# A graph network of four layers on one core: narrower one-hots and sums per tile of sorted edges, and one wide bias matmul

## The chip, the cores and the metric

The kernel runs on one core of one Trainium2 chip. Five instruction streams work side by side: TensorE (PE, matmuls), VectorE (DVE), ScalarE (ACT), GpSimd (POOL, which here only issues indirect DMAs) and SyncE (SP, which issues plain DMAs). They meet at semaphores. The metric is the device time of one execution in microseconds (us), lower is better. The kernel before takes 6858.94 us (median of 3 runs, 6856.23 to 6865.17).

## The reference

There are N = 100,000 nodes with 128 float32 features and E = 50,000 edges with the lists `src` and `dst`, sorted by `dst`. Four layers follow one another, each of the form x = x + layer(relu(layernorm(x))); everything of a layer needs the whole result of the one before it, since edges gather rows from anywhere.

```python
h = relu(layernorm(x))
msg = relu(concat(h[src], h[dst], edge_attr) @ W1 + b1) @ W2 + b2
x = x + segment_sum(msg, src)                              # layer 0 (mlp)
h = relu(layernorm(x))
x = x + segment_sum(edge_weight * h[src], dst) @ W.T + b    # layer 1 (wag)
h = relu(layernorm(x))
# layer 2 (gcn): A = normalised adjacency with self loops
x = x + relu(A @ (relu((A @ h) @ W1 + b1) @ W2) + b2)       # hidden 512; two sums, gc1 and gc2
h = relu(layernorm(x))
x = x + relu(segment_sum(h[src], dst) @ W + b)              # layer 3 (gra)
```

Layer 0 sums by `src`, which is in random order. The others sum by `dst`, which ascends.

## The kernel before

**Turns.** Nodes are handled 512 at a time, in 196 turns (196 x 512 = 100,352 = `NP`, so the last turn holds 160 real nodes, 99,840 to 99,999, and 352 spare rows). Edges are handled 512 at a time in 98 turns; the lists are filled up from 50,000 to 50,176 entries with `PAD_INDEX`, and a few more blocks of it stand behind them. `run` (L85) writes a step for every engine turn by turn, with lags between the engines' parts.

**Prelude.** DVE counts for each turn of nodes how many edges lie below its first node, and from that the place where the window of 384 edges (three tiles of 128, `WINDOW`, `TILES`) of each of the 196 turns begins, rounded down to a block of 16. POOL gathers the blocks, PE turns them round, and `win_src`, `win_dst`, `win_w` hold for each turn the window's indices and weights; `win_key` (L820) is `win_dst` less the turn's first node. One number, `lag_min`, says whether the lists are sorted and whether every window reaches to the end of its turn's edges; `ascends` (L804) is 1 where it is not negative.

**Layer 0** (`mlp_step`) has no choice: per turn of 512 edges POOL issues 8 indirect gathers of 128 rows (L658) and 4 indirect scatters that add 128 rows each to `x1` in DRAM (L670). SP meanwhile loads edge attributes and index rows.

**Two ways for layers 1 to 3.** `passes` (L435) reads `ascends` on every engine and branches once. Both ways compute the same.

- With `ascends` = 1 the *windowed* list runs, four passes over the 196 node turns: `w_x2_step`, `w_gcn_step`, `w_x3_step`, `w_out_step`. Each turn gathers its window's 3 x 128 rows (L703). `one_hot` (L1106) builds for each of the three tiles a 128 x 512 matrix `eq` that is 1 where the edge's key is the node, and PE multiplies rows and `eq` so that the sums of the turn's 512 nodes appear in PSUM, either feature-major (`sumsT` L1627 in w_x2, L1692 in w_out) or node-major (`split_sums`, `sums`). Column q*128 + c of `eq` stands for node 4c + q of the turn (`node_no`, L628). `product_of` (L1619) then does four 128x128 matmuls with the layer's weight, each followed by a 128x128 matmul that adds the bias row.
- With `ascends` = 0 the *batched* list runs, each pass in two parts: a part over the 98 edge turns and then a part over the 196 node turns, each part starting when the one before has landed in DRAM. An edge turn gathers 4 x 128 rows, sums them inside the batch, and adds the sums with 4 indirect scatters (the same lines L658 and L670, through `edge_step`, L650) to an array in DRAM: `wag_step` to `d1`, `plain_edges` of gc1, gc2 and gra to `s2`, `t2` and `s3`. Scatters run 3 turns behind the gathers (`batches`, L708), and each turn's scatters wait until those of the turn before have landed. The node parts are `x2_step`, `gcn_step`, `x3_step`, `out_step`; they load what was summed and finish the layer. Before the first edge part SP writes start values to all rows of `d1` (132 columns) and `s3` (`set_targets`, L551: 2 x 98 DMAs), and the first scatter to `d1` waits for all of them.

In `plain_edges` (L996) DVE does per edge turn t, in this order: wait until all scatters up to turn t-3 have landed, then copy turn t-1's scatter indices (L1003, L1004); set the gather indices of turn t+1 (L1011); then the keys and one-hots of turn t. POOL's order per turn is: 4 gathers of turn t, 4 scatters of turn t-3. In `wag_step` (L928) the next gather indices come first and the wait for the scatters second (L932, L935).

Of the kernel before, what the change touches and what calls it, by code (L numbers as in the profile page):

```python
# [5 lines left out]
F32R = mybir.dt.float32r  # L24
# [13 lines left out]
NR = NP + 512  # L38
PAD_INDEX = N
DW = D + 4  # L40
# [9 lines left out]
assert LIST % BLOCK == 0 and HALF <= 128  # L50
assert E % 2 == 0 and PAD_INDEX < NP


class Turn:

# [13 lines left out]


def i_times(i, k):
    return i if k == 1 else i * k


class Part:

    def __init__(self, count, lag, step):
        self.count, self.lag, self.step = count, lag, step


def run(eng, part, oldest=4):  # L85


    unroll = 4 if part.count == NODE_TURNS else 2
    first = part.lag + oldest
    first += (part.count - first) % unroll  # L90

    def turn(const, i=None):
        def at(k):
            if i is None and not 0 <= const - k < part.count:
                return None
            return Turn(i, const - k, 0 if i is None else unroll)
        part.step(at)

    for c in range(first):
        turn(c)  # L100
    with eng.Fori(0, (part.count - first) // unroll) as i:
        for u in range(unroll):
            turn(first + u, i)
    for c in range(part.count, part.count + part.lag):
        turn(c)


def wait_past(eng, sem, value):
# [3 lines left out]


class Steps:


# [13 lines left out]
    def end(self):  # L130
        assert self.done == self.per_turn, (self.done, self.per_turn)


def build(nc, x, src, dst, ea, ew, m1_w1, m1_b1, m1_w2, m1_b2, l1_w, l1_b, g_w1, g_b1, g_w2, g_b2, l3_w, l3_b, out):
# [11 lines left out]
    with ctx:  # L146
# [13 lines left out]


        ident = sb("ident", [128, 128])
# [3 lines left out]
        lag_col = sb("lag_col", [128, 1])  # L166
        lag_min = sb("lag_min", [1, 1])
        ascends = sb("ascends", [1, 1], I32)
        zero = sb("zero", [128, 8 * D])
# [53 lines left out]


        rows = sb("rows", [128, 2, 8, 128])
# [24 lines left out]
        dout = sb("dout", [128, 2, 4, DW])  # L250


# [40 lines left out]
        class Edge:  # L293


            def __init__(self, tag, norm=True, lead=False):
# [22 lines left out]
        class Flow:  # L319

            def __init__(self, loads, stores, after):
# [13 lines left out]
        class Node(Flow):  # L337


# [17 lines left out]


        class Windowed(Flow):

# [23 lines left out]
        gra_scale_steps = sem("gra_scale_steps")  # L386
        product = sem("window_product")
        bias_rows_zeroed = sem("bias_rows_zeroed")
        win_iotas = sem("window_iotas")
# [45 lines left out]
        def passes(eng, prepare, windowed, batched):  # L435


            eng.wait_ge(flag_ready, 1)
            flag = eng.value_load(ascends[0:1, 0:1], min_val=0, max_val=1)
            with eng.If(flag == 1):  # L440
                for before, part in windowed:
                    before()
                    if part:
                        run(eng, part)
            with eng.Else():
                prepare()
                for before, *parts in batched:
                    before()
                    for part in parts:
                        if part:  # L450
                            run(eng, part)
# [8 lines left out]
        def xn2(t):  # L460

            return xn[:, 4 * t.slot():4 * t.slot() + 4, :]

        def window_lists(buf):

            return buf[0:HALF, :, :].rearrange("g u f -> g (u f)")[:, 0:3 * WINDOW]
# [4 lines left out]
        block = ctx.enter_context(nc.Block())  # L471


        @block.sync
        def _(sp):
# [91 lines left out]
            def node_io(flow, inputs_read, ins, outs, sums=None):  # L567


                def step(at):  # L570
# [45 lines left out]


        @block.gpsimd
        def _(pool):
# [30 lines left out]
            def edge_step(e, of, tiles, rows_read, to, buf, lag, target_set):  # L650


                def step(at):
# [20 lines left out]
            def gather_window_blocks():  # L674


                gate((blocks_out, 64), (window_block_set, 2))
                for h, buf in enumerate((na, nt)):
                    to = buf[0:HALF, :, :].rearrange("g u f -> g (u f)")
                    for j in range(BLOCKS):  # L680
                        pool.indirect_dma_start(to[:, 3 * BLOCK * j:3 * BLOCK * (j + 1)], None,
                                                blocks[:, :, :].rearrange("a j b -> a (j b)"),
                                                bass.IndirectOffsetOnAxis(ap=window_block[:, h, j:j + 1], axis=0))\
                            .then_inc(blocks_in, 16)
# [38 lines left out]
            ])  # L723


        @block.vector
        def _(dve):
# [60 lines left out]
            dve.wait_ge(start_steps, 12)  # L788
            V.tensor_tensor(lag_col[:, :], over_col[:, :], up_col[:, :], ALU.min).then_inc(lag_ready, 1)
            dve.wait_ge(loads, 16 * n_const)  # L790
# [9 lines left out]
            V.tensor_copy(l1wT[:, :], bank[0][:, 0:128]).then_inc(wT_out, 1)  # L800
            dve.wait_ge(lag_psum, 1)
            V.tensor_reduce(lag_min[:, :], bank[7][0:1, 0:128], AX.X, ALU.min).then_inc(tables_f, 1)
            dve.wait_ge(tables_f, 4)
            V.tensor_scalar(ascends[:, :], lag_min[:, :], 0.0, None, ALU.is_ge).then_inc(flag_ready, 1)  # L804


            dve.wait_ge(blocks_in, 2 * BLOCKS * 16)
# [12 lines left out]
            V.tensor_tensor(win_key[:, :, :], win_dst[:, :, :], base_f[:, :, :], ALU.subtract).then_inc(start_steps, 1)  # L820
            dve.wait_ge(start_steps, 13)
            dve.wait_ge(tables, 64)
# [44 lines left out]
            def leaders(steps, t):  # L867


                for s in range(4):  # L870
# [7 lines left out]
                return V.tensor_tensor(sidx[:, t.slot(), :], off2[:, :], key[:, t.slot(), :], ALU.add)  # L878


# [45 lines left out]


            def wag_step(at):  # L928
# [30 lines left out]
            wlead = Steps(dve, wag.dve_lead, 6 + 1)  # L959


# [65 lines left out]


            def gcn_step(at):
# [23 lines left out]


            x3steps = Steps(dve, n_x3.dve, 2)
# [13 lines left out]


            osteps = Steps(dve, n_out.dve, 1)

            def out_step(at):
                t = at(1)
                if t:
# [8 lines left out]
                    osteps.end()  # L1084


# [19 lines left out]
            def one_hot(w, t):  # L1106

                wait_past(dve, w.summed, t.n - 1)
                for s in range(TILES):
                    ins = V.tensor_scalar(eq[:, t.slot(), s, :].bitcast(F32R), node_no[:, :], win(win_key, t)[:, s:s + 1], None, ALU.is_equal)  # L1110
                ins.then_inc(w.eq_ready, 1)
# [131 lines left out]

            x1_whole = lambda: dve.wait_ge(mlp.scattered, 64 * EDGE_TURNS)
            passes(dve, nothing, [
# [9 lines left out]
            ])  # L1255


        @block.scalar
        def _(act):
# [24 lines left out]


            def mlp_step(at):
# [21 lines left out]


            def wag_step(at):  # L1310
# [9 lines left out]
                if at(1):  # L1320
                    sums_out(wag, at(1), bank[1], dout)


# [24 lines left out]


            def gcn_step(at):  # L1350
# [9 lines left out]


            def gra_step(at):
# [7 lines left out]


            def out_step(at):
                t = at(0)
                act.wait_ge(n_out.turned, t.n + 1)
                S.activation(nT[:, t.slot(), :], bank[0][:, :], ACT.Copy).then_inc(n_out.turned_out, 1)


# [70 lines left out]


        @block.tensor  # L1450
        def _(pe):
# [11 lines left out]
            ins.then_inc(counts_psum, 1)  # L1463
            pe.wait_ge(lag_ready, 1)
            T.transpose(bank[7][0:1, 0:128], lag_col[:, :], ident[:, :]).then_inc(lag_psum, 1)
            pe.wait_ge(wT_out, 1)
# [3 lines left out]
            for h, buf in enumerate((nb, no)):  # L1470
                of = window_lists(buf)
                for l in range(3):
                    for s in range(TILES):
                        if n >= 4:
                            pe.wait_ge(win_out, n - 3)
                        T.transpose(bank[n % 4][:, 0:HALF], of[:, WINDOW * l + 128 * s:WINDOW * l + 128 * s + 128], ident[0:HALF, 0:HALF]).then_inc(win_psum, 1)
                        n += 1

            def turn_rows(to, of):
# [13 lines left out]
            def split_sums(to, t, tiles):  # L1493
# [7 lines left out]
                return ins  # L1501


# [35 lines left out]


            def wag_step(at):
# [15 lines left out]
            def plain_sums(e):  # L1557
# [7 lines left out]
                return step  # L1565


# [25 lines left out]


            def gra_step(at):
                t = at(0)
                if t:
# [3 lines left out]
                    batch_sums(bank[6], lambda s: xn[:, s, :], t.slot()).then_inc(gra.summed, 1)  # L1601


# [13 lines left out]


            def product_of(t, weight, bias, done):  # L1619

                for s in range(4):
                    f = slice(128 * s, 128 * s + 128)
                    T.matmul(bank[2 + t.slot()][:, f], nT[:, t.slot(), f], weight[:, :], start=True, stop=False)
                    ins = T.matmul(bank[2 + t.slot()][:, f], ones[:, :].bitcast(F32R), bias_split[:, bias, :].bitcast(F32R), start=False, stop=True)
                ins.then_inc(done, 1)

            def sumsT(w, t, of):  # L1627
                wait_past(pe, w.sums_out, t.n - 1)
                for s in range(TILES):
                    ins = T.matmul(bank[t.slot()][:, :], of[:, s, :], eq[:, t.slot(), s, :], start=(s == 0), stop=(s == TILES - 1))  # L1630
                return ins
# [53 lines left out]
            def w_out_step(at):  # L1685
                t = at(2)
                if t:
                    pe.wait_ge(out_split, t.n + 1)
                    wait_past(pe, w_out.sums_out, t.n - 1)
                    for s in range(TILES):  # L1690
                        for part in (low, high):
                            ins = T.matmul(bank[t.slot()][:, :], part[:, t.slot(), s, :].bitcast(F32R), eq[:, t.slot(), s, :].bitcast(F32R),  # L1692
                                           start=(s == 0 and part is low), stop=(s == TILES - 1 and part is high))
# [23 lines left out]


# [21 lines left out]
```

## Time and profile before

| | |
|---|---|
| median of 3 runs | 6858.94 us |
| the profiled execution, first to last instruction (span) | 6855.1 us |
| instructions | 125,027 |
| busy: PE, DVE, POOL, ACT | 83%, 65%, 57%, 39% of the span |
| bytes moved by DMA | 841.67 MB |
| issues of L658 and L670 (layer 0: 8 and 4 per turn) | 784 and 392 |
| issues of L703 (windowed gathers) | 1176 + 588 + 588 |

The times of the rows below are microseconds from the span's start. A busy share is the mean over a stage; what a stage is worth is read from what each turn in it waits for. L703 is a line of the windowed list alone, and L658 and L670 were issued for layer 0 alone.

### The profile page before, as it was taken

What the parts mean: (1) busy time and instruction counts of PE and PEld (TensorE: products, weight loads), DVE (VectorE), ACT (ScalarE), POOL (GpSimd) and SP (SyncE); (2) the same over time, 40 slices, a digit from 0 to 9 for tenths busy, and PEclk for the clock granted to TensorE, in tenths of its full rate; (3) what the DMA queues carried; (4) which work ended last, traced back from release to release, by engine and by line L of the source; (5) the groups of instructions that cost most, each with busy time, mean ns of one, the idle gap of its engine ahead of it and who ended that gap; (6) DMA issues with size and microseconds to landing.
All of it is one profiled execution on the core that took longest, in us unless ns stands there. A gap on an engine that the chain in (4) does not pass through costs nothing.

```text
span 6855.1 us, 125027 instructions
## 1 busy us (share of the span) xinstructions
PE 5711.8 (83%) x34916; PEld 4488.8 (65%) x34916; DVE 4489.0 (65%) x15852; ACT 2673.0 (39%) x6665; POOL 3876.1 (57%) x3601
## 2 busy tenths in 40 slices
PE   0388888888879999998999999999998777767777
PEld 0255555555556666666888888888887666656666
DVE  7244444444448999998555555555555888878888
ACT  0233333343425666665111111111112333357777
POOL 1578777777775444443333333333333777767776
PEclk9988888888889999999999999999999999999999
DMA  9533333333334555554222222222223777766666
GB/s 214 158 67 64 65 65 65 66 64 66 64 60 151 165 165 166 162 165 154 72 71 72 72 72 72 72 72 72 72 72 111 243 241 245 246 178 181 181 181 171
DMA packets 571153, 841.67 MB, mean 123 GB/s; under 512 B 177676, under 2 KB 255930, under 8 KB 570298
## 3 DMA queue, kind: packets, MB, share of 16 engines
q1 hardware_dynamic: 411846, 557.30, 26.2%
q0 software_dynamic: 158336, 232.35, 16.7%
q10 hardware_dynamic: 915, 51.38, 2.2%
q8 instruction: 24, 0.39, 0.0%
q14 instruction: 32, 0.25, 0.0%
HBM read 555.73 MB, written 336.12 MB: 130 GB/s over the span
## 4 chain that ended last, share of the span: by engine, by line
PE 38%; POOL 18%; DVE 16%; issue 16%; DMA 8%; ACT 2%; DVEq 1%; POOLq 0%; SPq 0%; ACTq 0%
PE bank L1587 10%; PE bank L1592 10%; PE bank L1499 8%; POOL x L670 7%; POOL rows L658 6%; POOL rows L703 4%; DMA rows<-x,wgidx 3%; PE bank L1655 2%; DMA x<-mout,sidx 2%; DMA rows<-z,wgidx 2%; DVE eq L1110 2%; DVE stats L844 2%; PE bank L1692 2%; DVE nstats L844 2%; PE bank L1630 2%
## 5 line engine op out<-in xcount | busy, mean ns | idle before, releaser
L703 POOL DMA_INDIRECT rows<-x,wgidx x1176 | 1166.7, 992 | 784.4 <-ACT xn L1276 456.3
L703 POOL DMA_INDIRECT rows<-h,wgidx x588 | 622.6, 1059 | 1344.0 <-DVE wgidx L1097 1178.7
L1110 DVE TENSOR_SCALAR eq<-node_no,win_key 128x512 fp32r<-128x512 f32 x2352 | 1012.9, 486 | 12.1 <-PE bank L1655 8.6
L1499 PE MATMUL bank<-low,eq 128*128 128x128 f32 x3920 | 967.7, 294 | 19.2 <-DVE eq L1110 18.4
L658 POOL DMA_INDIRECT rows<-in_x_dram,gidx x784 | 777.3, 991 | 284.2 <-issue 221.0
L1499 PE MATMUL bank<-high,eq 128*128 128x128 f32 x3920 | 897.8, 277 | 0.0
L844 DVE BATCH_NORM_STATS2 stats<-rows 128x6 f32<-128x128 f32 x1960 | 426.3, 280 | 596.8 <-DMA rows<-in_x_dram,gidx 533.4
L1499 PEld LDWEIGHTS bank<-low,eq 128*128 128x128 f32 x3920 | 757.9, 193 | 66.3 <-issue 47.8
L1499 PEld LDWEIGHTS bank<-high,eq 128*128 128x128 f32 x3920 | 759.2, 194 | 46.1 <-issue 46.1
L1655 PE MATMUL bank<-rows,eq 128*128 128x128 f32 x4704 | 583.3, 282 | 219.8 <-DMA rows<-z,wgidx 118.1
L703 POOL DMA_INDIRECT rows<-z,wgidx x588 | 611.5, 1040 | 257.7 <-issue 161.2
L1587 PE MATMUL bank<-gw,nhid 128*128 128x128 f32 x6272 | 732.7, 275 | 1.8 <-issue 1.8
L1587 PEld LDWEIGHTS bank<-gw,nhid 128*128 128x128 f32 x6272 | 715.8, 192 | 3.0 <-issue 3.0
L670 POOL DMA_INDIRECT x<-mout,sidx x392 | 638.8, 1630 | 136.8 <-issue 118.0
L1655 PEld LDWEIGHTS bank<-rows,eq 128*128 128x128 f32 x4704 | 551.3, 196 | 251.6 <-issue 251.6
L1592 PE MATMUL bank<-nT,gw 128*128 128x512 f32 x1568 | 707.5, 594 | 0.7 <-ACT nT L1402 0.7
L1630 PE MATMUL bank<-eq,xw 128*128 128x512 f32 x1176 | 569.0, 621 | 120.9 <-DVE xw L1135 82.8
L1270 ACT ACTIVATE sd<-mv,eps_c 128x3 f32<-128x3 f32 (+1 forms) x490 | 143.4, 293 | 1308.6 <-DVE mv L848 1306.5
L1534 PE MATMUL bank<-w2c,ehid 128*128 128x128 f32 x1568 | 366.0, 397 | 282.6 <-ACT ehid L1296 282.6
L1359 ACT ACTIVATE nhid<-bank,gb 128x512 f32<-128x512 f32 x392 | 269.3, 687 | 786.4 <-PE bank L1592 786.4
L1276 ACT ACTIVATE xn<-rows,nmr,rstd 128x128 f32<-128x128 f32 x1372 | 558.2, 491 | 0.5 <-DVE nmr L856 0.5
L1051 DVE TENSOR_SCALAR nhid<-bank,gb 128x512 f32<-128x512 f32 x392 | 294.4, 751 | 371.3 <-PE bank L1592 350.5
(153 smaller groups left out, 10945.1 us busy)
## 6 DMA issues: line engine op xcount, KB each, us to landing
na<-x SPq DMA_DIRECT2D x392, 256.0 KB
x<-nt SPq DMA_DIRECT2D x196, 256.0 KB
h<-no SPq DMA_DIRECT2D x196, 256.0 KB
na<-h SPq DMA_DIRECT2D x196, 256.0 KB
z<-no SPq DMA_DIRECT2D x196, 256.0 KB
na<-z SPq DMA_DIRECT2D x196, 256.0 KB
nb<-x SPq DMA_DIRECT2D x196, 256.0 KB
x<-no SPq DMA_DIRECT2D x196, 256.0 KB
```

The lines of the kernel that those rows point to most:

```text
L658: pool.indirect_dma_start(rows[:, new.slot(), s, :], None, of, bass.IndirectOffsetOnAxis(ap=gidx[:, new.slot(), s:s + 1], axis=0))\
L670: pool.indirect_dma_start(to, bass.IndirectOffsetOnAxis(ap=sidx[:, old.slot(), s:s + 1], axis=0), buf[:, old.slot(), s, :], None, compute_ ...
L703: pool.indirect_dma_start(rows4(t)[:, s, :], None, of, bass.IndirectOffsetOnAxis(ap=wgidx[:, t.slot(4), s:s + 1], axis=0))\
L844: steps.inc(V.bn_stats(st[:, s, :], rows_of(s)))
L1110: ins = V.tensor_scalar(eq[:, t.slot(), s, :].bitcast(F32R), node_no[:, :], win(win_key, t)[:, s:s + 1], None, ALU.is_equal)
L1276: ins = S.activation(to[:, s, :], of[:, s, :], func, bias=nmr[:, t.slot(), s:s + 1], scale=rstd[:, t.slot(), s:s + 1])
L1499: ins = T.matmul(to[:, f], eq[:, t.slot(), s, f].bitcast(F32R), part[:, t.slot(), s, :].bitcast(F32R), start=(s == 0 and part is low), sto ...
L1534: T.matmul(bank[5][:, f], ehid[:, c, f], w2c[:, c, :], start=(c == 0), stop=False)
L1587: ins = T.matmul(bank[5][:, f], nhid[:, c, f], gw2[:, c, :], start=(c == 0), stop=(c == 3))
L1592: T.matmul(bank[1 + c][:, :], gw1[:, 128 * c:128 * c + 128], of, start=True, stop=True).then_inc(ghid_psum, 1)
L1630: ins = T.matmul(bank[t.slot()][:, :], of[:, s, :], eq[:, t.slot(), s, :], start=(s == 0), stop=(s == TILES - 1))
L1655: ins = T.matmul(to[:, f], eq[:, t.slot(), s, f], rows4(t)[:, s, :], start=(s == 0), stop=(s == TILES - 1))
```

## The change

1. A constant `REACH` gives for each of the window's three tiles a range of node columns c: 0 to 87, 32 to 127, 80 to 127, so nodes 0 to 351, 128 to 511 and 320 to 511 of the turn. `reached` cuts a tile's 512 columns down to that range (352, 384 and 192 columns), and `one_hot`, `sumsT` and `w_out_step`'s sums work on the cut alone; `eq` is zeroed once before the windowed list.
2. `lag_min` also takes in, over all 196 turns: 351 less the largest key of tile 0, the smallest key of tile 1 less 128, and the smallest key of tile 2 less 320. `ascends` is computed after the window tables for it.
3. `PAD_INDEX` goes from N to NP.
4. `product_of` adds the bias by one 128x512 matmul ahead of the four weight matmuls.

```diff
-PAD_INDEX = N
+PAD_INDEX = NP
...
+REACH = ((0, 88), (32, 128), (80, 128))
...
+        def reached(cols, s):
+
+            lo, hi = REACH[s]
+            return cols.rearrange("p (q c) -> p q c", q=4)[:, :, lo:hi]
...
-            V.tensor_tensor(lag_col[:, :], over_col[:, :], up_col[:, :], ALU.min).then_inc(lag_ready, 1)
+            V.tensor_tensor(margin[:, TILES:TILES + 1], over_col[:, :], up_col[:, :], ALU.min).then_inc(start_steps, 1)
...
-            dve.wait_ge(start_steps, 13)
+            dve.wait_ge(start_steps, 14)
+            for s, (lo, hi) in enumerate(REACH):
+                V.tensor_reduce(margin[:, s:s + 1], win_key[:, :, s], AX.X, ALU.min if lo else ALU.max).then_inc(start_steps, 1)
+            dve.wait_ge(start_steps, 14 + TILES)
+            for s, (lo, hi) in enumerate(REACH):
+                sign, limit = (1.0, -4.0 * lo) if lo else (-1.0, 4.0 * hi - 1.0)
+                V.tensor_scalar(margin[:, s:s + 1], margin[:, s:s + 1], sign, limit, ALU.mult, ALU.add).then_inc(start_steps, 1)
+            dve.wait_ge(start_steps, 14 + 2 * TILES)
+            V.tensor_reduce(lag_col[:, :], margin[:, :], AX.X, ALU.min).then_inc(lag_ready, 1)
+            dve.wait_ge(lag_psum, 1)
+            V.tensor_reduce(lag_min[:, :], bank[7][0:1, 0:128], AX.X, ALU.min).then_inc(tables_f, 1)
+            dve.wait_ge(tables_f, 4)
+            V.tensor_scalar(ascends[:, :], lag_min[:, :], 0.0, None, ALU.is_ge).then_inc(flag_ready, 1)
...
-                    ins = V.tensor_scalar(eq[:, t.slot(), s, :].bitcast(F32R), node_no[:, :], win(win_key, t)[:, s:s + 1], None, ALU.is_equal)
+                    ins = V.tensor_scalar(reached(eq[:, t.slot(), s, :], s).bitcast(F32R), reached(node_no[:, :], s), win(win_key, t)[:, s:s + 1], None, ALU.is_equal)
...
-            x1_whole = lambda: dve.wait_ge(mlp.scattered, 64 * EDGE_TURNS)
+            def x1_whole():
+
+                dve.wait_ge(mlp.summed, EDGE_TURNS)
+                V.memset(eq[:, :, :, :], 0.0).then_inc(eq_zeroed, 1)
+                dve.wait_ge(eq_zeroed, 1)
+                dve.wait_ge(mlp.scattered, 64 * EDGE_TURNS)
...
+                bias4 = bias_split[:, bias, :].bitcast(F32R).rearrange("p (a f) -> p a f", a=1).to_broadcast([128, 4, 128])
+                T.matmul(bank[2 + t.slot()][:, :], ones[:, :].bitcast(F32R), bias4, start=True, stop=False)
                 for s in range(4):
                     f = slice(128 * s, 128 * s + 128)
-                    T.matmul(bank[2 + t.slot()][:, f], nT[:, t.slot(), f], weight[:, :], start=True, stop=False)
-                    ins = T.matmul(bank[2 + t.slot()][:, f], ones[:, :].bitcast(F32R), bias_split[:, bias, :].bitcast(F32R), start=False, stop=True)
+                    ins = T.matmul(bank[2 + t.slot()][:, f], nT[:, t.slot(), f], weight[:, :], start=False, stop=(s == 3))
...
-                    ins = T.matmul(bank[t.slot()][:, :], of[:, s, :], eq[:, t.slot(), s, :], start=(s == 0), stop=(s == TILES - 1))
+                    ins = T.matmul(reached(bank[t.slot()][:, :], s), of[:, s, :], reached(eq[:, t.slot(), s, :], s), start=(s == 0), stop=(s == TILES - 1))
```

On DVE, at the end of the prelude, the kernel before computes `ascends` ahead of the window tables (`nb` and `no` hold the gathered blocks):

```order
L798 CAST dummy_f<-dummy_i 128x4
L800 COPY l1wT<-bank 128x128
L802 TENSOR_REDUCE lag_min<-bank 1x1
L804 TENSOR_SCALAR ascends<-lag_min 1x1
L809 COPY nb<-na 98x1152
L809 COPY no<-nt 98x1152
L817 COPY win_src<-bank 128x98 x3
```

In the changed kernel DVE computes it behind them, from `win_key`, and ahead of the first gather indices of layer 0:

```order
L776 COPY win_dst<-bank 128x98 x3
L776 COPY win_w<-bank 128x98 x3
L779 TENSOR_TENSOR win_key<-win_dst,base_f 128x588
L782 TENSOR_REDUCE margin<-win_key 128x1 x3
L786 TENSOR_SCALAR margin<-margin 128x1 x3
L788 TENSOR_REDUCE lag_col<-margin 128x1
L790 TENSOR_REDUCE lag_min<-bank 1x1
L792 TENSOR_SCALAR ascends<-lag_min 1x1
L804 TENSOR_SCALAR gidx<-src_f 128x4
```

The flag has moved behind the tables, and its value now depends on the keys in them. On PE, a turn of the windowed list's first pass in the kernel before:

```order
L1630 MATMUL bank<-eq,xw 128x512 x3
L1642 MATMUL bank<-ones,eq 128x2 x12
L1623 MATMUL bank<-l1wT,nT 128x128
L1624 MATMUL bank<-bias_split,ones 128x128
L1623 MATMUL bank<-l1wT,nT 128x128
L1624 MATMUL bank<-bias_split,ones 128x128
```

The same turn in the changed kernel:

```order
L1584 MATMUL bank<-eq,xw 128x4x88
L1584 MATMUL bank<-eq,xw 128x4x96
L1584 MATMUL bank<-eq,xw 128x4x48
L1596 MATMUL bank<-ones,eq 128x2 x12
L1575 MATMUL bank<-bias_split,ones 128x512
L1578 MATMUL bank<-l1wT,nT 128x128 x4
```

The three sums have 352, 384 and 192 columns instead of 512 each, and one bias matmul stands ahead of the four products instead of one behind each. The rows of the batched list are the same in both kernels.

## Rows read from the trace of the kernel before

**Rows 1.** Windows by stage: mlp, then the four windowed passes w_x2, w_gcn, w_x3, w_out

```profile
core 0: us, PE busy (x) PEld busy (x) DVE busy (x) ACT busy (x) POOL busy (x), PEclk, DMA share, GB/s
...
254.00:2048.00 1794.00, 1466.17 (x7448) 1040.60 (x7448) 814.67 (x3626) 680.20 (x1568) 1416.09 (x1176) 0.88 0.36 64
2048.00:3200.00 1152.00, 1051.77 (x5710) 752.20 (x5710) 1044.52 (x5154) 711.47 (x2084) 566.40 (x588) 0.97 0.52 162
3200.00:5216.00 2016.00, 1996.11 (x13364) 1618.23 (x13364) 1112.42 (x2289) 405.87 (x653) 622.63 (x588) 0.99 0.24 73
5216.00:6052.00 836.00, 607.10 (x4843) 568.40 (x4842) 682.47 (x1586) 255.86 (x792) 611.47 (x588) 0.98 0.75 232
6052.00:6855.10 803.10, 584.53 (x3528) 504.61 (x3528) 695.56 (x2744) 618.36 (x1568) 600.26 (x588) 0.98 0.62 176
```

**Rows 2.** Timeline of POOL in mlp; start, duration, engine, instruction, idle before it

```profile
1203.62 1.62 POOL L670 DMA_INDIRECT x<-mout,sidx  x1 [0.30 <-issue]
...
1209.52 1.55 POOL L670 DMA_INDIRECT x<-mout,sidx  x1 [0.30 <-issue]
1211.38 1.01 POOL L658 DMA_INDIRECT rows<-in_x_dram,gidx  x1 [0.30 <-issue]
...
1216.73 0.94 POOL L658 DMA_INDIRECT rows<-in_x_dram,gidx  x1 [0.30 <-DVE gidx L833]
...
1221.73 1.63 POOL L670 DMA_INDIRECT x<-mout,sidx  x1 [0.30 <-issue]
```

**Rows 3.** The chain that ended last, in mlp; start, duration, what

```profile
1209.52 3.29 DMA x<-mout,sidx
```

**Rows 4.** The same chain at the end of mlp

```profile
2034.93 3.28 DMA x<-mout,sidx
2038.25 0.74 issue
2039.00 1.56 POOL x L670
```

**Rows 5.** Timeline of DVE in mlp

```profile
1204.90 1.65 DVE L844 BATCH_NORM_STATS2 stats<-rows 128x6 f32<-128x128 f32 x8 [5.23 <-DMA rows<-in_x_dram,gidx]
...
1207.34 1.65 DVE L862 TENSOR_SCALAR eq<-idx_row,key 128x512 fp32r<-128x512 f32 x4
...
1212.84 0.75 DVE L871 SCALAR_TENSOR_TENSOR junk<-idx_row,key,rank 128x512 f32<-128x512 f32 x1 [3.54 <-DMA x<-mout,sidx]
...
1215.92 0.16 DVE L878 TENSOR_TENSOR sidx<-off,key 128x4 int32<-128x4 f32 x1
```

**Rows 6.** Windows of the prelude, while x is copied; columns as in Rows 1

```profile
100.00:150.00 50.00, 1.86 (x9) 1.48 (x9) 48.27 (x161) 0.00 (x0) 1.79 (x2) 1.00 0.99 328
```

**Rows 7.** Timeline of SP at the end of mlp

```profile
2006.62 0.35 SPq L524 DMA_DIRECT2D idx_row<-src_pad  x1
2047.91 1.76 SPq L578 DMA_DIRECT2D na<-x  x4
```

**Rows 8.** The chain in w_gcn, one turn of PE

```profile
5182.89 0.46 PE bank L1482 x4
5183.35 3.57 PE bank L1587 x32
5186.93 3.44 PE bank L1592 x8
5190.36 2.63 PE bank L1499 x24
```

**Rows 9.** Timeline of DVE in w_x3, one turn

```profile
5522.48 1.50 DVE L1110 TENSOR_SCALAR eq<-node_no,win_key 128x512 fp32r<-128x512 f32 x3
...
5523.97 0.68 DVE L1202 TENSOR_TENSOR ntmp<-na,bank 128x512 f32<-128x512 f32 x1
...
5525.39 0.69 DVE L1214 SCALAR_TENSOR_TENSOR no<-nhid,nb 128x512 f32<-128x512 f32 x1
```

**Rows 10.** The chain at the end of w_out

```profile
6818.59 1.67 PE bank L1692 x6
```

More of the change, by code:

```diff
@@ L50 @@
 assert LIST % BLOCK == 0 and HALF <= 128
-assert E % 2 == 0 and PAD_INDEX < NP
+assert E % 2 == 0 and DUMMY <= PAD_INDEX < NR
+REACH = ((0, 88), (32, 128), (80, 128))
+assert len(REACH) == TILES
 class Turn:
@@ L167, in build @@
         lag_min = sb("lag_min", [1, 1])
+        margin = sb("margin", [128, TILES + 1])
         ascends = sb("ascends", [1, 1], I32)
@@ L387, in build @@
         product = sem("window_product")
+        eq_zeroed = sem("eq_zeroed")
         bias_rows_zeroed = sem("bias_rows_zeroed")
@@ L800, in _ @@
             V.tensor_copy(l1wT[:, :], bank[0][:, 0:128]).then_inc(wT_out, 1)
[L801 to L804, printed above, removed]
             dve.wait_ge(blocks_in, 2 * BLOCKS * 16)
@@ L1463, in _ @@
             ins.then_inc(counts_psum, 1)
-            pe.wait_ge(lag_ready, 1)
-            T.transpose(bank[7][0:1, 0:128], lag_col[:, :], ident[:, :]).then_inc(lag_psum, 1)
             pe.wait_ge(wT_out, 1)
@@ L1477, in _ @@
                         n += 1
+            pe.wait_ge(lag_ready, 1)
+            T.transpose(bank[7][0:1, 0:128], lag_col[:, :], ident[:, :]).then_inc(lag_psum, 1)
             def turn_rows(to, of):
@@ L1691, in w_out_step @@
                         for part in (low, high):
-                            ins = T.matmul(bank[t.slot()][:, :], part[:, t.slot(), s, :].bitcast(F32R), eq[:, t.slot(), s, :].bitcast(F32R),
+                            ins = T.matmul(reached(bank[t.slot()][:, :], s), part[:, t.slot(), s, :].bitcast(F32R), reached(eq[:, t.slot(), s, :], s).bitcast(F32R),
                                            start=(s == 0 and part is low), stop=(s == TILES - 1 and part is high))
```

## The prediction

> **What bounds the kernel now.** I read the busy times by stage first, then the timelines of POOL and DVE in layer 0 (mlp), then the chain of waits in each stage. After mlp, which ends at 2048, come four passes of 196 turns each with 588 indirect DMAs on POOL, 3 per turn: the windowed list runs [rows 1]. w_x2 takes 5.88 us a turn (1152 / 196) with DVE busy 91% of it; w_gcn 10.29 us with PE busy 99%; w_x3 4.27 us and w_out 4.10 us, where no engine is over 90% and POOL's three gathers fill about 3.75 us of each turn [rows 1]. In mlp POOL never rests: a turn is four scatters and eight gathers, 1203.62 to 1221.73, 18.11 us [rows 2].
>
> **Which list will run.** This decides everything, and no duration enters it. The last node turn starts at node 99,840, and with the reference's inputs 62 of the 50,000 edges have a `dst` from there on (160 nodes of 100,000 take some 80 in any draw). Its window starts at edge 49,936 (the start 49,938 rounded down to 16). So tile 0 of that window holds 64 edges and 64 entries of padding. With `PAD_INDEX` = NP their key is 100,352 - 99,840 = 512. The new test takes the largest key of tile 0 over all turns, 512, and forms 351 - 512 = -161. (Among real edges the largest key of tile 0 is 331, so those alone would pass; tiles 1 and 2 pass, with padding far above their limits.) `lag_min` is then -161, `ascends` 0, and all engines take the batched list. In the kernel before, the keys were no part of the flag. So I expect the narrow one-hots, the narrow sums and the wide bias matmul never to run, and the four windowed passes, 4807 us [rows 1], to be replaced by four edge parts and four node parts.
>
> **The sum, part by part.** The batched list doesn't run in this trace, so each part is built from the nearest rows, with both ends.
>
> *Prelude and mlp.* Three reductions over 196 columns, three tiny operations, one PE transpose and two small steps now lie ahead of the first gather indices: nine dependent steps, about 3 us (small DVE operations take 0.16 [rows 5]); at most 10. mlp itself is the same: +3.
>
> *Start values.* SP's last load of mlp is issued at 2006.62 [rows 7]; then it writes `d1` (98 x 1024 rows of 528 bytes) and `s3` (of 512 bytes), 104.4 MB. While x is copied the DMA engines moved 328 GB/s at share 0.99 [rows 6]; at that rate it is 318 us, so until 2325. At w_x3's 232 GB/s [rows 1] it would be 450. Nothing hides it: POOL gathers three turns and then its first scatter waits.
>
> *The edge part of wag.* Scatters are issued in 7.76 us a turn (1203.62 to 1211.38), four gathers behind them in 5.35 [rows 2]: POOL bound, 13.1 us a turn. DVE's loop must be shorter than that: after the landing of a turn's scatters it does the leaders (1212.84 to 1216.08, 3.24), half the statistics row (0.8), one-hots (1.65) [rows 5] and about 2.4 of small steps and one product, 8.1 in all, and this sits on 5.35 + 5.90 + 3.29 of POOL and landing [rows 2, 3]; but the loop spans two turns, since wag sets the next gather indices before it waits, so 22.6 + 0.8 over two turns is 11.7 a turn, below 13.1. All 98 scatter groups and 94 gather groups come after 2325: 760 + 503 + 10 = 1273, to 3598. Ends: 12.8 a turn (the quicker gathers, 5.00 [rows 2]) and the 15.4 of the next part.
>
> *The edge parts of gc1, gc2 and gra.* Here POOL can't run ahead. DVE's step t starts with the wait for scatters up to turn t-3, which are the last thing that POOL issues in its turn t; only then does DVE set the gather indices of turn t+1. So a turn is a closed chain: four gathers 5.00, first to last scatter 5.90 [rows 2], last scatter's issue to landing 3.29 [rows 3], two small DVE operations with their gaps 0.5 [rows 5], POOL's restart after a wait 0.74 [rows 4]. That is 15.4 us, where POOL alone would need 12.8. 95 such turns, three with gathers alone and three with scatters alone, with entry and drain: 1525 each, three times. Ends: 12.8 if the wait is hidden, and mlp's whole 18.1.
>
> The landing is 1.74 us behind the end of POOL's part (3.29 less 1.55 [rows 2, 3]). The Trainium skill, page DMA: Bandwidth & Descriptors, section Anatomy of one DMA, gives about 2.0 us fixed plus bytes over 436 GB/s, so 2.15 us for these 64 KB; by it a turn of this chain would be 15.8 and the sum about 120 us more. The trace's 1.74 is what I use.
>
> *Node part x2.* Loads of `x1` and `d1`, stores of x2, h2, s2: 1.319 MB a turn. w_x3 moved 232 GB/s at share 0.75, so 309 at full share [rows 1]: 4.27 us a turn. DVE has some 3.5 us of work there (one add 0.68 [rows 9], half the statistics row [rows 5], small steps), so DMA decides. I take 4.4 with 20 for start and end: 882. Upper end 8.1 (w_x2's 162 GB/s [rows 1]).
>
> *Node part gcn.* PE's turn of w_gcn without its sums: transposes 0.46, second product 3.57, hidden 3.44, so 7.47, where w_gcn has 2.63 more [rows 8]. In the batched step the second product of a turn also waits for the last evacuation of the hidden layer issued just before it: some 1 us (0.68 for such a DVE operation [rows 9] and its semaphores), of which the 0.46 of transposes cover half. 8.0 us a turn, with 25 for start and end 1593. Ends 7.47 and w_gcn's 10.29; the granted clock was 0.99 there, and 0.88 in mlp, where PE was 82% busy [rows 1], so PE idling more could cost up to 1 us a turn, which lies inside.
>
> *Node parts x3 and out.* Two loads and a store, 0.786 MB a turn: 2.55 us at 309 GB/s. DVE needs 2.05 for x3 (three operations of 0.68 [rows 9]). I take 2.6 for x3 (530 with its ends) and 2.9 for out (588), where PE turns a tile only after the next one's load. Upper ends 4.27 and 4.10, the windowed turns [rows 1].
>
> Chain of sums: 2325, wag 3598, x2 4480, gc1 6005, gcn 7598, gc2 9123, x3 9653, gra 11,178, out 11,766; +3 for the prelude. The profiled span is 6855.1 and the median 6858.9, 4 more: 11,773, say 11,770 us.
>
> **The rivals.**
>
> *The flag stays 1* (I misread the padding or the order of the window's entries), and the change does what it says. Columns fall from 1536 to 928, by 40%. In w_x2, DVE bound, three one-hots of 1.50 [rows 9] lose at most 0.58 a turn, 114 us. w_gcn is held by PE's 10.1 us of work, of which nothing is cut, and w_x3 by gathers and DMA: 0. In w_out PE's six matmuls of 1.67 [rows 10] lose 0.66 and DVE 0.58, but POOL's 3.75 stops it after 0.35 a turn, 68 us. Together 6680 us, faster, and at worst 6860. For it: only that the trace shows the windowed list now. Against it: the arithmetic above. It decides as soon as `lag_min` is not negative.
>
> *POOL hides the wait.* If gc1, gc2 and gra ran at POOL's 12.8 us like mlp, which also waits for its scatters and yet has POOL full [rows 2], the three would lose 98 x 2.6 us each: 11,010. Against it: mlp sets its indices a turn of eight gathers ahead, these parts don't.
>
> *The node parts don't reach the DMA engines' limit* but run at the windowed passes' pace, their loads, stores and semaphores in turn: x2 8.1, x3 4.27, out 4.10 us a turn. That is 725 + 327 + 235 more: 13,060. For it: no windowed pass moved more than 232 GB/s [rows 1]; against it: POOL's gathers held those, and the node parts have none.
>
> **How the numbers follow.** Forecast 60% (its own range 11,300 to 12,400), POOL hides the wait 13%, slow node parts 22%, flag stays 1 5%. All low ends together would give 10,700, all high ends 14,600; 11,000 to 12,800 leaves out about 2 in 10: the flag's 5%, over half of the slow node parts, a little below. A measurement of this kernel can tell 0.2% from no change, so the first three are all slower: 95%; the flag's case is faster in 4.5% and same in 0.5%.
>
> **What would show it.** Right: no instruction of `one_hot` or `product_of` in the trace, POOL with 784 + 4 x 392 gathers and 5 x 392 scatters from the two lines of `edge_step`, POOL idle about 2.6 us per turn in three edge parts, a gap near 300 us of POOL before wag's first scatter, PE near 94% busy in gcn's node part alone. Wrong in size: turns of gc1 near 12.8 or above 17, or node turns of x2 above 6. Wrong altogether: 588 gathers per pass from the windowed line and a span below 6900.

## The result and the profile after

The changed kernel takes 11,572.6 us (median of 4 runs, 11,572.6 to 11,584.5) against 6857.6: a ratio of 1.688, 95% interval 1.685 to 1.690. The forecast was 11,770. One of the six runs of e8 below took 7097.2 us at a mean granted clock of 0.83, where the other five had 0.95, and is left out of that experiment's numbers.

The windows of the profile after, one row per part of the batched list (layer 0; the wait for the start values, with the first turns behind it; wag's edges; x2's nodes; gc1's edges; gcn's nodes; gc2's edges; x3's nodes; gra's edges; the output's nodes). Columns as in [rows 1]:

```profile
core 0: us, PE busy (x) PEld busy (x) DVE busy (x) ACT busy (x) POOL busy (x), PEclk, DMA share, GB/s
...
257.00:2065.00 1808.00, 1468.76 (x7448) 1043.10 (x7448) 814.24 (x3624) 680.86 (x1568) 1415.42 (x1176) 0.88 0.37 74
2065.00:2299.00 234.00, 11.97 (x31) 5.63 (x32) 17.72 (x78) 6.53 (x17) 16.02 (x17) 0.52 0.94 375
2299.00:3712.00 1413.00, 671.62 (x1539) 310.73 (x1538) 700.14 (x2863) 278.53 (x670) 1030.58 (x768) 0.73 0.35 54
3712.00:4375.70 663.70, 0.00 (x0) 0.00 (x0) 498.87 (x2747) 399.44 (x1176) 0.00 (x0) 0.50 1.04 390
4375.70:5908.00 1532.30, 580.33 (x3136) 562.15 (x3136) 209.52 (x684) 58.52 (x98) 1010.91 (x784) 0.67 0.31 50
5908.00:7516.00 1608.00, 1508.19 (x8624) 1081.05 (x8624) 550.44 (x787) 386.47 (x588) 0.14 (x1) 1.00 0.28 96
7516.00:9048.00 1532.00, 580.59 (x3136) 562.42 (x3136) 209.48 (x684) 58.53 (x98) 1010.53 (x784) 0.67 0.32 50
9048.00:9466.00 418.00, 0.00 (x0) 0.00 (x0) 390.51 (x590) 0.00 (x0) 0.41 (x1) 0.50 1.02 370
9466.00:11012.00 1546.00, 580.68 (x3136) 563.46 (x3136) 338.52 (x1665) 237.75 (x588) 1022.00 (x784) 0.67 0.32 50
11012.00:11570.60 558.60, 342.54 (x2352) 278.15 (x2352) 271.09 (x392) 117.05 (x196) 0.00 (x0) 0.97 0.84 275
```

The four rows of the windowed list in [rows 1] are gone; no gather has the line of the windowed list any more: POOL issued 2352 gathers and 1960 scatters, all from the two lines of `edge_step`, as forecast. POOL's share falls to 48% of the span, since its edge parts (1031 us busy of 1413, 1011 of 1532) stand between node parts in which it does nothing. In the node parts of x2 and x3 PE has no work, and the DMA engines' share is 1.04 and 1.02 at 390 and 370 GB/s, where [rows 1] had at most 232 GB/s. The mean granted clock fell from 0.956 to 0.757 of 2.4 GHz: where PE waits, as in the edge parts (0.67 to 0.73), it is at the lower of its two levels for a good part of the time.

The chain of waits in gc1, start, duration, what was waited for or done:

```profile
5014.78 3.34 DMA s<-mout,sidx
...
5018.27 0.08 DVE sidx L799
...
5018.51 0.18 DVE gidx L804
5018.81 0.81 issue
5019.62 1.13 POOL rows L625
...
5024.84 1.63 POOL s L637
...
5030.53 3.31 DMA s<-mout,sidx
```

This is the closed chain of the forecast, and it closes after 5030.53 - 5014.78 = 15.75 us: the last scatter's landing (3.34, [rows 3] had 3.29), two small DVE operations with their gaps (0.69), POOL's restart (0.81), four gathers to the first scatter (5019.62 to 5024.84, 5.22), first to last scatter (5.69). 15.4 was forecast.

The same view in wag:

```profile
3015.84 3.33 DMA d<-dout,sidx
...
3019.87 2.10 DVE junk L841 x7
...
3024.13 0.66 DVE xw L917
...
3024.83 6.46 PE bank L1505 x8
3031.34 0.47 issue
3031.81 1.64 ACT xn L1243 x4
3033.49 0.82 issue
3034.32 1.01 POOL rows L625
```

Here the forecast failed. Behind the landing and DVE's leaders stand four 512-column matmuls (x8, two passes each) that take 6.46 us, and behind them ACT's normalising (1.64) and POOL's restart; only then do gathers start again.

And in x2's node part:

```profile
3996.98 4.86 DMA s<-no
...
4001.93 0.70 DVE nt L939
...
4005.04 1.25 ACT no L1307 x3
4006.31 0.35 SPq L555
...
4006.76 5.10 DMA s<-no
```

Three turns hang in one loop: the last store's landing (4.86 to 5.10), then DVE adds, ACT normalises, SP issues the next store; 4006.76 - 3996.98 = 9.78 us for three turns. The landing is longer than a 64 KB scatter's 3.3, at a DMA share of 1.04; whether the DMA engines, SP or this loop set the pace is what e5 asks.

### The profile page after: what moved, and what is told of

It reads as the page before. It is cut to its first block, busy times and chain, and to the rows that moved or that the text cites. A ratio compares the mean times of both kernels' runs of the same rounds, so it can differ in the third digit from the quotient of the medians.

```text
span 11570.6 us, 115017 instructions
## 1 busy us (share of the span) xinstructions
PE 5750.8 (50%) x29428; PEld 4411.4 (38%) x29428; DVE 4141.3 (36%) x14577; ACT 2225.0 (19%) x4999; POOL 5565.4 (48%) x4385
## 4 chain that ended last, share of the span: by engine, by line
POOL 23%; PE 17%; issue 15%; DMA 13%; DVE 8%; SPq 1%; ACT 1%; DVEq 1%; POOLq 1%; ACTq 0%
POOL rows L625 9%; POOL s L637 8%; PE bank L1543 6%; PE bank L1548 6%; DMA s<-mout,sidx 6%; POOL t L637 4%; DMA t<-mout,sidx 3%; DMA s<-no 2%; POOL d L637 2%; PE bank L1505 2%; PE bank L1569 1%; DMA d<-dout,sidx 1%; DVE ntmp L1028 1%; DVE ntmp L1026 1%; DMA nb<-s 1%
## 5 line engine op out<-in xcount | busy, mean ns | idle before, releaser
L1449 PE MATMUL bank<-rows,eq 128*128 128x128 f32 x6272 | 1160.9, 370 | 2549.0 <-DVE eq L833 1825.7
L1449 PEld LDWEIGHTS bank<-rows,eq 128*128 128x128 f32 x6272 | 1124.6, 282 | 2585.3 <-issue 1879.1
L625 POOL DMA_INDIRECT rows<-x,gidx x784 | 810.8, 1034 | 1280.2 <-DMA x<-no 417.9
L637 POOL DMA_INDIRECT s<-mout,sidx x784 | 1240.2, 1582 | 253.0 <-issue 239.8
L1449 PE MATMUL bank<-xn,eq 128*128 128x128 f32 x3136 | 580.7, 370 | 1382.4 <-ACT mout L1250 934.5
L1449 PEld LDWEIGHTS bank<-xn,eq 128*128 128x128 f32 x3136 | 563.5, 283 | 1399.6 <-ACT xn L1243 928.2
L833 DVE TENSOR_SCALAR eq<-idx_row,key 128x512 fp32r<-128x512 f32 x1960 | 823.0, 482 | 232.6 <-DMA idx_row<-dst_pad 205.7
L841 DVE SCALAR_TENSOR_TENSOR junk<-idx_row,key,rank 128x512 f32<-128x512 f32 x784 | 543.9, 749 | 993.2 <-DMA d<-dout,sidx 640.9
L637 POOL DMA_INDIRECT d<-dout,sidx x392 | 637.9, 1627 | 129.8 <-issue 112.2
L637 POOL DMA_INDIRECT t<-mout,sidx x392 | 620.0, 1582 | 126.2 <-issue 118.6
```

The lines of the kernel that those rows point to most:

```text
L625: pool.indirect_dma_start(rows[:, new.slot(), s, :], None, of, bass.IndirectOffsetOnAxis(ap=gidx[:, new.slot(), s:s + 1], axis=0))\
L637: pool.indirect_dma_start(to, bass.IndirectOffsetOnAxis(ap=sidx[:, old.slot(), s:s + 1], axis=0), buf[:, old.slot(), s, :], None, compute_ ...
L833: ins = V.tensor_scalar(eq[:, t.slot(), s, :].bitcast(F32R).rearrange("q (b k p) -> q b k p", k=2, p=128), idx_row[:, t.slot(), :].rearran ...
L841: steps.inc(V.scalar_tensor_tensor(out=junk[:, s, :], in0=idx_row[:, t.slot(), :], scalar=key[:, t.slot(), s:s + 1], in1=rank[:, s, :], op ...
L1449: ins = T.matmul(to[:, f], eq[:, slot, s, f], of(s), start=(s == 0), stop=(s == 3))
```

## The experiments

**e1_padding_in_reach: the change with its flag at 1.**

```diff
-PAD_INDEX = NP
+PAD_INDEX = NP - 512 + 330
...
+        def summed_cols(cols, s):
+            return cols if s == 0 else reached(cols, s)
...
-T.matmul(reached(bank[t.slot()][:, :], s), of[:, s, :], reached(eq[:, t.slot(), s, :], s), ...
+T.matmul(summed_cols(bank[t.slot()][:, :], s), of[:, s, :], summed_cols(eq[:, t.slot(), s, :], s), ...
```

> The changed kernel with PAD_INDEX = 100,170 (key 330 in the last turn: inside all three ranges) and with tile 0's sums over all 512 columns; its one-hots stay cut, and the columns of eq that they don't write are zero. Sums of 1088 columns in place of 1536 and one-hots of 928. Theory (the padding's key alone turned the flag): the windowed list runs again, no scatter beyond layer 0's 392, and the change is worth what the rival of the prediction priced: w_x2 some 0.5 us a turn and w_out some 0.3 shorter, w_gcn and w_x3 as before, 6690 us in all (6620 to 6860). Rival (something else keeps the flag at 0, the lists' order or the windows' reach): 11,570 us again.

6785.6 us (6769.2 to 6798.8), ratio 0.989 (0.988 to 0.991). The windowed list ran, so the padding's key was what turned the flag. Of the forecast 170 us some 75 came. The four windowed passes of this run, columns as in [rows 1]:

```profile
2049.00:3188.00 1139.00, 932.93 (x5292) 724.94 (x5292) 1018.53 (x5296) 754.23 (x2156) 561.38 (x588) 0.94 0.55 169
3188.00:5193.00 2005.00, 1991.01 (x13328) 1612.95 (x13328) 1030.56 (x2162) 386.32 (x588) 562.74 (x588) 0.99 0.23 71
5193.00:5989.00 796.00, 584.40 (x4704) 554.19 (x4704) 615.65 (x1567) 250.43 (x784) 601.76 (x588) 0.97 0.78 242
5989.00:6767.00 778.00, 505.21 (x2940) 440.76 (x2940) 640.58 (x2744) 626.02 (x1568) 573.44 (x588) 0.94 0.64 182
```

w_gcn is untouched, as forecast. This run isn't quite the change with its flag at 1. In the change the sums of tile 0, whose matmul alone has `start=True`, cover nodes 0 to 351, so those of nodes 352 to 511 begin with a later tile's matmul and `start=False`; here tile 0's matmul covers all 512. With tile 0's sums cut too nothing was measured: neither what that is worth nor what it adds up to is shown.

**e2_before_batched: the other list without the change.**

```diff
-            V.tensor_scalar(ascends[:, :], lag_min[:, :], 0.0, None, ALU.is_ge).then_inc(flag_ready, 1)
+            V.tensor_scalar(ascends[:, :], lag_min[:, :], 1.0e6, None, ALU.is_ge).then_inc(flag_ready, 1)
```

> The kernel before with its flag held at 0 and nothing of the change. Theory (the whole difference is the other list): 11,570 us within 0.3%, the same stages within 1%. Rival (a part of the 4715 us comes from the change itself: the padding rows sent to another row of DRAM, the later flag): over 40 us away from it, in layer 0 or in the edge parts.

11,567.3 us (11,559.6 to 11,575.1): the changed kernel's 11,572.6 within 0.05%. Its wag, x2 and gc1, columns as in [rows 1]:

```profile
2293.00:3715.00 1422.00, 680.74 (x1543) 312.89 (x1541) 696.62 (x2863) 278.77 (x671) 1035.07 (x769) 0.73 0.34 53
3715.00:4375.00 660.00, 0.00 (x0) 0.00 (x0) 498.85 (x2747) 399.40 (x1176) 0.00 (x0) 0.50 1.04 392
4375.00:5906.00 1531.00, 581.71 (x3136) 563.54 (x3136) 209.67 (x684) 58.51 (x98) 1009.44 (x784) 0.66 0.32 50
```

These are the rows 2299, 3712 and 4375.70 of the changed kernel within 1%. The whole difference is the list. Of the edits themselves only the 3 us of the forecast can be seen: layer 0's first gather is issued at 257.15 in the changed kernel and at 253.91 here.

**e3_next_indices_first: the closed chain opened.**

```diff
                 def step(at):
                     t, old = at(0), at(1)
+                    if t:
+                        set_next_gidx(e, t, (src_f,))
                     if old:
                         wait_past(dve, e.scattered, 64 * (old.n - 1))
...
                     psteps.begin(t)
-                    set_next_gidx(e, t, (src_f,))
```

> The changed kernel with one edit in plain_edges: the gather indices of turn t+1 are set before the wait for the scatters of turn t-3, as wag does it. Theory (a closed chain of gathers, scatters, landing, indices, restart sets the 15.6 to 15.75 us turns of gc1, gc2 and gra): POOL runs ahead, turns of 12.8 to 13.1, some 2.7 us less on 3 x 95 turns, 10,800 us in all (10,750 to 10,870), and POOL without idle time in the three parts. Rival (the rate at which scatters land, or PE at a lower clock, sets the turn): no change, 11,570 within 30.

10,805.9 us (10,802.9 to 10,808.8), 767 less. POOL's timeline in gc1 of this run, columns as in [rows 2]:

```profile
5012.12 1.63 POOL L637 DMA_INDIRECT s<-mout,sidx  x1 [0.30 <-issue]
...
5019.68 1.01 POOL L625 DMA_INDIRECT rows<-h,gidx  x1 [0.30 <-issue]
...
5025.08 1.63 POOL L637 DMA_INDIRECT s<-mout,sidx  x1 [0.30 <-issue]
```

A turn is 5025.08 - 5012.12 = 12.96 us, and POOL waits for nothing: gathers and scatters follow one another with the 0.30 between any two instructions. Neither the rate at which scatters land nor PE's lower clock sets the 15.75: with two lines on DVE in the other order the landing is hidden behind POOL's own work.

**e4_normalise_first: ACT's order in wag.**

```diff
             def wag_step(at):
                 if at(0):
                     root(wag, at(0), 4)
+                    wait_past(act, xw_ready, at(0).n)
+                    normalise(wag, at(0), 4, ACT.Relu)
                 if at(1):
                     act.wait_ge(aggT_psum, at(1).n + 1)
                     S.activation(hTs[:, :], bank[0][:, :], ACT.Copy).then_inc(aggT_out, 1)
-                if at(0):
-                    wait_past(act, xw_ready, at(0).n)
-                    normalise(wag, at(0), 4, ACT.Relu)
```

> The changed kernel with one edit on ACT in wag_step: the normalising of turn n stands before the copy of the transposed sums of turn n-1. Theory (wag's 14.4 us turn, where 13.1 was forecast, comes from ACT: the normalising that frees the row buffers for the next gathers waits in order behind that copy, and so behind four 512-column matmuls that take 6.5 us at the lower clock): turns of 13.1, 130 us less, 11,440 us in all, POOL full in wag. Rival (DVE's two-turn loop was priced too short): wag as it was, 11,570 within 30.

11,430.0 us (11,425.1 to 11,435.0), 143 less. POOL's timeline in wag of this run:

```profile
3013.09 1.63 POOL L637 DMA_INDIRECT d<-dout,sidx  x1 [0.30 <-issue]
...
3020.94 1.02 POOL L625 DMA_INDIRECT rows<-x,gidx  x1 [0.30 <-issue]
...
3026.29 1.62 POOL L637 DMA_INDIRECT d<-dout,sidx  x1 [0.31 <-issue]
```

A turn is 13.20 us with POOL full, the 13.1 of the forecast. What had been missing from it was ACT: the copy that waits for PE stood in order ahead of the normalising that frees the row buffers.

**e5_sixth_dma_256k and e5b_sixth_dma_32k: what sets x2's node part.**

```diff
-n_x2 = Node("n_x2", 2, 3, None, ("inputs", "dve"))
+n_x2 = Node("n_x2", 3, 3, None, ("inputs", "dve"))
...
-node_io(n_x2, n_x2.inputs_read, [(x1, na), (d1, nb)],
+node_io(n_x2, n_x2.inputs_read, [(x1, na), (d1, nb), (x1, nhid)],
...
+                            count = 64 if buf is nhid else 512          # e5b alone
```

> The changed kernel with one more load of 256 KB per turn in x2's node part (x1 once more, into a buffer that this part doesn't use). x2's node part took 664 us where 882 was forecast, at DMA share 1.04 and 390 GB/s. Theory (the DMA engines set it, and 309 GB/s was too low a limit because it was read from a stage in which 64 KB gathers share the engines): 1.58 MB a turn in place of 1.32, 20% more, 664 to 795 us, 11,700 in all. Rival (SP's issuing sets it): also some 130 us more, since the issues go from five to six; the next run tells them apart. Second rival (DVE, 75% busy there, or a loop of waits sets it): under 40 us more.

> As the run before, but the sixth DMA of a turn moves 32 KB (16 partitions) in place of 256. Theory (bytes through the DMA engines): 2.5% more bytes, 664 to 680 us, 11,590 in all. Rival (SP's issuing, five to six per turn): 130 us more, 11,700.

11,702.2 us, 130 more, with 256 KB; 11,656.1 us, 83 more, with 32 KB, which is what neither theory said. The part itself, 256 KB first, then 32 KB, columns as in [rows 1]:

```profile
3712.00:4504.00 792.00, 0.00 (x0) 0.00 (x0) 499.10 (x2747) 399.45 (x1176) 1.57 (x1) 0.50 1.04 392
```

```profile
3715.00:4462.00 747.00, 0.00 (x0) 0.00 (x0) 498.85 (x2747) 399.41 (x1176) 1.57 (x1) 0.50 1.01 355
```

With 256 KB the rate is the changed kernel's (392 and 390 GB/s) and the time grows with the bytes: 20% more bytes, 19% more time (664 to 792). With 32 KB the rate falls to 355, so something else gives the pace, and the chain shows what:

```profile
4001.16 0.37 SPq L556
4001.62 0.38 SPq L556
4002.10 0.43 SPq L556
...
4002.79 0.53 SPq L548
...
4003.51 0.55 SPq L548
4004.15 0.40 SPq L548
...
4004.75 0.36 SPq L556
```

SP's six issues now follow one another without a gap to wait in, some 3.8 us a turn (747 / 196), 0.63 each. In 500 us of this part (3800 to 4300) SP waits 2 us for ACT here, and 47 us in the changed kernel. At 0.63 five issues would be 3.2 us, an estimate, just below the 3.39 that the changed kernel takes (664 / 196). So the DMA engines set the part as it is, and SP's issuing lies some 7% behind. The second rival is out: 130 us more isn't under 40.

**e6_wide_bias_alone** is the kernel before with `product_of` as the change has it.

> The kernel before with the 512-column bias matmul alone. PE's product of a turn loses three bias matmuls of two passes over the four products, some 0.25 us in w_x2 and w_out. Theory (w_x2 is paced by DVE, w_out by PE and DVE in turn): nothing in w_x2, at most 0.1 us a turn in w_out, 0 to 20 us less in all. Rival (PE is what w_x2 and w_out wait for): 0.25 us on 392 turns, 100 us less.

6854.1 us (11 runs, 6850.7 to 6857.7) against 6856.7 (15 runs): ratio 0.9995 (0.9986 to 1.0004). Nothing that can be measured.

**e7_reach_alone** is e1 with the four bias matmuls of before.

> The first run's kernel (padding key inside the ranges, tile 0's sums whole) with the four bias matmuls of before. Theory (the 75 to 90 us that the change gives come from the cut one-hots on DVE): nearly all of it, 6770 to 6800. Rival (they come from the bias on PE): 6850.

6785.0 us (6780.5 to 6791.1), ratio 0.990 (0.988 to 0.991): the gain of e1 is the cut's alone.

**e8_one_hots_cut and e9_sums_cut: the cut in its two halves**, e7 with one of them undone.

```diff
+            return cols                                              # e8: sums whole
...
+V.tensor_scalar(eq[:, t.slot(), s, :].bitcast(F32R), node_no[:, :], ...   # e9: one-hots whole
```

> The kernel of the run reach_alone (6785 us) with the sums whole again: only the one-hots stay cut. The prediction priced the cut at 182 us and 72 came. Theory (in w_x2 DVE gives the pace, so the one-hots bring what is gained there, some 50 us, and cutting the sums brings nothing there but a lower granted clock, 0.93 to 0.94 against 0.97): 6790 to 6810, and w_x2 as short as with both, 1139 to 1150 us. Rival (PE gives a good part of the pace): less than half of the gain, over 6825.

> The same with the one-hots whole and the sums cut. Theory: w_x2 as before, some 1190 us; a few us in w_out, where PE and DVE follow one another in a turn; 6835 to 6855. Rival (PE gives a good part of the pace): over half of the 72 us, under 6820.

One-hots alone: 6816.1 us (five runs, 6808.5 to 6830.2), ratio 0.994 (0.993 to 0.996), between what the theory and the rival gave. Sums alone: 6861.2 us, ratio 1.0005 (0.9996 to 1.0014), 6 us above the theory's range. Both: 0.990. One half brings 42 us, the other none, both together 72. The stages, from a pass's first gather to the next pass's, and for the whole of w_x2 the busy time of PE and DVE and the mean granted clock:

| | w_x2 | w_gcn | w_x3 | w_out | w_x2: PE | DVE | clock |
|---|---|---|---|---|---|---|---|
| before | 1192 | 2005 | 807 | 803 | 1081 | 1074 | 0.97 |
| e9, sums cut | 1198 | 2006 | 809 | 799 | 993 | 1070 | 0.91 |
| e8, one-hots cut | 1187 | 2005 | 795 | 780 | 1126 | 1011 | 0.93 |
| e7, both | 1150 | 2005 | 798 | 779 | 977 | 1019 | 0.93 |

The one-hots bring all of w_x3's gain and nearly all of w_out's. In w_x2 neither half brings much alone, which I had not expected of e8. Two windows there, e8 first and then e9, columns as in [rows 1]; e8's ends before the pass's last turns, as that of [rows 1] does, and e9's holds the whole pass:

```profile
2049.00:3196.00 1147.00, 1095.88 (x5705) 764.95 (x5705) 984.04 (x5154) 711.21 (x2083) 567.94 (x588) 0.93 0.52 163
```

```profile
2049.00:3250.00 1201.00, 993.04 (x5880) 789.52 (x5880) 1070.27 (x5299) 752.35 (x2156) 565.43 (x589) 0.91 0.53 161
```

With the one-hots cut DVE falls to 984 us, where [rows 1] has 1045 for the same 5154 instructions, and PE stands at 1096 of 1147: PE takes over. Its matmuls are those of before, yet over the whole pass they take 1126 us in place of 1081, at a granted clock of 0.93 in place of 0.97; these 44 us more of PE stand against 63 us less of DVE. With the sums cut PE falls to 993 and DVE stays at 1070 of 1201. Before, the two engines were within 8 us of each other, and only cutting both shortens the stage. Why the clock fell in e8, where no matmul was cut, and what e8 would have given at 0.97, is not shown.

## Why the prediction was right, step by step

*Which list runs*: right, and it is the whole result. e1 moves the padding's key from 512 to 330 and the windowed list is back; e2 shows the same time without any of the change.

*The sum*, forecast and measured: until wag's first scatter 2328 and 2299; wag 1273 and 1413; x2 882 and 664; gc1 1525 and 1532; gcn 1593 and 1608; gc2 1525 and 1532; x3 530 and 418; gra 1525 and 1546; output 588 and 559. The differences are -29, +140, -218, +7, +15, +7, -112, +21, -29, together -198: 11,770 became 11,572. The total was good partly by luck: terms too small by 190 in all, wag's above all, stood against terms too large by 388.

*The edge parts of gc1, gc2, gra*: right in mechanism and to 1.5% in size, as e3 shows by opening the chain: 767 us came, where the rival "POOL hides the wait" was priced at 764. By the figures of the Trainium skill, page DMA: Bandwidth & Descriptors, section Anatomy of one DMA, 64 KB take 2.15 us, an estimate, with the setup counted in; the chain after has 3.34 from issue to landing. The prediction had set those 2.15 behind POOL's part, where the chain has 3.34 less some 1.56 of POOL's part, 1.78. The turn came out near what that use of the figure would have given, 15.8, but through slower gathers (5.22 for 5.00), small DVE operations (0.69 for 0.5) and restarts (0.81 for 0.74), against quicker scatters (5.69 for 5.90).

*wag*: the step "DVE's loop must be shorter than that ... 11.7 a turn" failed. It followed DVE alone. The loop that decides runs through PE and ACT too: rows by DVE, four matmuls of 512 columns on PE, the copy on ACT, and behind the copy, in ACT's order, the normalising for which the next gathers wait. And it used no PE time at the lower level: such a 512-column pass takes 0.81 us in the chain above (6.46 / 8; mean granted clock of the part 0.73), where w_gcn's take 0.43 (3.44 / 8 [rows 8], clock 0.99). e4 takes ACT's order away and the turn is POOL's 13.2.

*x2 and x3*: right that DMA decides x2 (e5), wrong in its limit. "232 GB/s at share 0.75, so 309 at full share" took the share for a scale that ends at the measured rate over the share; these transfers moved 390 GB/s. That the 64 KB gathers beside them made w_x3's share costly, as I supposed for e5, is not shown: the output's node part has no gathers, and its 275 GB/s at 0.84 would give 327 by the same rule. In x3 DVE's 2.05 us a turn, which I named, is now as near as DMA's: 418 / 196 = 2.13, DVE busy 93%.

*The start values*: right that nothing hides them, wrong in rate and in the wait. SP's first write is issued at 2012.86 and its next load, of wag's index rows, at 2267.10, behind the last write. Between 2065 and 2277 the DMA engines moved 409 GB/s, where 328 was used [rows 6]; the 375 of the window above takes in 22 us more, in which the first turns run. SP's timeline, then POOL's:

```profile
2267.10 22.99 SPq L494 DMA_DIRECT2D idx_row<-dst_pad  x4
```

```profile
2281.65 1.09 POOL L625 DMA_INDIRECT rows<-x,gidx  x1 [200.14 <-ACT xn L1243]
```

POOL gathers two turns, not three, and what then waits 200 us, not "near 300", is a gather and not the first scatter: it needs ACT's normalising, which follows DVE's step, and DVE waits until 2277.22 for the index rows that SP loads behind all start values. The first scatter comes at 2299, when the first turns have gone through. So the writes took 264 us at most (2012.86 to 2277), 54 less than forecast, and 22 us behind them had not been counted.

*The rival with the flag at 1* was priced 182 us below the kernel before and measured 72 to 77 below, with tile 0's sums whole. Two things were off. The one-hots did not shrink with their columns. The windows of w_x2 for the instructions on `eq` alone, in the kernel before and in e1; stretch, DVE busy and count, granted clock, DMA share and rate:

```profile
2049.00:3188.00 1139.00, 246.42 (x569) 0.97 0.52 162
```

```profile
2049.00:3188.00 1139.00, 196.62 (x588) 0.94 0.55 169
```

Per turn that is 1.30 us (246.42 over 569 / 3 turns) against 1.00 (196.62 over 196): 0.30 for 40% fewer columns, where 0.58 had been taken off the 1.50 of [rows 9]. (A straight line through these two sums would leave some 0.18 us per one-hot that doesn't go with the columns: an estimate from two points.) And w_x2 was not "DVE bound": PE gave its pace as much as DVE, as e8 and e9 show, and 42 (e7) to 53 us (e1) came of 114. The mean granted clock there fell from 0.97 [rows 1] to 0.94 in e1, which gives part of the cut back; since it was 0.93 in e8 too, where PE's work is whole, it isn't PE's smaller work alone that lowers it. In w_x3 9 to 11 us came where nothing was forecast, in w_out 24 or 25 of 68. POOL's gathers, 4% of its chain of waits before, are 32% in e1: POOL stops it, as the rival had it, but at turns of 3.97 us (778 / 196) and not of 3.75.

## What to carry to other kernels

A test that chooses between two code paths is part of the kernel's time: when an edit feeds it new numbers, put the extreme inputs through it by hand (here the padding of the last, short tile) before any duration is added up. When a path is forecast that no trace shows, follow each loop through all the engines in their own order, and ask of every in-order engine what stands ahead of the instruction that frees a buffer. Before an engine's work is cut, look for the second engine that is busy to within a few per cent of it; halves of such an edit can each bring nothing.

## What the runs showed of the hardware

Plain transfers of 256 KB with nothing beside them moved 390 to 397 GB/s at a DMA share of 1.04 to 1.05, and the start values' writes 409 GB/s at 1.02, well above what a share of 0.75 at 232 GB/s led me to expect. A share above 1 means that the times of packets overlap, so the share isn't a scale of what is left. SP issued six DMAs a turn in 3.8 us, 0.63 us each, when it waited for next to nothing (e5b). The same matmuls of w_x2 kept PE busy for 1081 us at a mean granted clock of 0.97 and for 1126 us at 0.93 (e8). Three one-hots of 928 columns in all took 1.00 us where three of 1536 took 1.30.
